# Where TensorE adds the pair of an earlier row block: between the own and the listed products

## The edit

The listed products become a function of their own, and the loop calls it behind the pair. For row block i the order on TensorE was own products of i, listed products of i, pair of i-2; it is now own products of i, pair of i-2, listed products of i. The pair's wait moves along with it. No other engine's program changes.

```diff
             def row_of_products(i):
                 pe.wait_ge(own_loaded, 16 * i + 16)
                 for c in range(CH):
                     pe.wait_ge(tile_evac, units * (i * CH) + (c + 1))
                     ins = block_products(a_block(HI, i, i), a_block(LO, i, i), UNIT, c, True, False)
                 ins.then_inc(own_used, 1)
+
+            def row_of_listed(i):
+
                 with pe.Fori(0, units) as g:
                     v = units * i + g
                     for b in range(UNIT):
...
             for i in range(KB + LAG):
                 if i < KB:
                     row_of_products(i)
                 if i >= LAG:
                     pe.wait_ge(x1_ready, units * (i - LAG + 1))
                     aggregate(4, x1_pair, [i - LAG])
+                if i < KB:
+                    row_of_listed(i)
```

## The program it belongs to

```python
S = laplacian(adj)                       # A * dinv[:, None] * dinv[None, :]
S = eye + t[0] * S + t[1] * (S @ S)
S = laplacian(S)
S = S * (rank(-S, axis=-1) < 4)          # the four best of each row
x = layernorm(x + (S @ x) @ W.T + b)     # layer 0: gives x1
Ax = adj @ x                             # layer 1
x = layernorm(x + 1.0 - 0.1 * x - 0.01 * sum(x * Ax, axis=1))
# layers 2 and 3: adj @ x, a small product with a weight, a norm
```

## Where the time went without the edit

| what | before |
|---|---|
| median time of three runs | 560.53 us |
| time of the profiled execution | 565.04 us |
| span of its trace | 563.3 us |
| mean granted clock of TensorE | 0.961 |
| TensorE matmul busy | 415.2 us (74%) |
| VectorE busy | 390.8 us (69%) |
| GpSimd busy | 199.7 us (35%) |
| DMA, moved in all | 115.35 MB |
| chain that ended last: DVE, DMA, issue, PE, POOL, ACT | 29%, 19%, 18%, 13%, 10%, 7% |

### Profiler output for the unedited kernel

One profiled execution on the slowest core, in us unless ns is written; L12 is line 12 of the kernel. 1 busy time (PEld: TensorE's weight loads), 2 busy tenths in 40 slices (PEclk: granted clock), 3 DMA queues, 4 the chain that ended last, 5 costly groups with the idle time before them and its releaser, 6 DMA issues.

```text
span 563.3 us, 14300 instructions
## 1 busy us (share of the span) xinstructions
PE 415.2 (74%) x5420; PEld 282.1 (50%) x5420; DVE 390.8 (69%) x847; ACT 183.8 (33%) x320; POOL 199.7 (35%) x224
## 2 busy tenths in 40 slices
PE   2854455545577549999989998899999763696883
PEld 2754354445577514444444444445444333595883
DVE  3765788778779790677757677677777585647755
ACT  5668788889165570001011101010011100110112
POOL 1010000000200704577777777677777722000000
PEclk9999999999999999999999999999999995599797
DMA  8775888885400605988898888788888700000001
GB/s 221 223 250 215 280 269 244 267 266 219 150 3 3 236 24 190 338 321 312 299 362 327 313 312 334 278 315 318 308 310 343 266 9 12 1 3 3 2 3 39
DMA packets 27567, 115.35 MB, mean 205 GB/s; under 512 B 12240, under 2 KB 12368, under 8 KB 14544
## 3 DMA queue, kind: packets, MB, share of 16 engines
q0 software_dynamic: 13312, 61.75, 29.2%
q1 hardware_dynamic: 14208, 52.89, 29.0%
HBM read 108.46 MB, written 17.83 MB: 224 GB/s over the span
## 4 chain that ended last, share of the span: by engine, by line
DVE 29%; DMA 19%; issue 18%; PE 13%; POOL 10%; ACT 7%; SPq 1%; DVEq 1%; POOLq 1%; ACTq 0%
DMA slots<-adj 8%; DMA listed_f<-adjT,picks 6%; POOL gathered L443 4%; DMA gathered<-xw,gather_idx 4%; PE bank L1059 3%; POOL listed_f L420 3%; POOL slots L429 3%; PE bank L1061 3%; PE bank L1060 3%; DVE row L660 2%; DVE row L781 2%; DVE next_best L868 2%; DVE slots L656 2%; ACT row L536 2%; DVE row L859 2%
## 5 line engine op out<-in xcount | busy, mean ns | idle before, releaser
L1072 PE MATMUL bank<-ident,slots 128*128 128x128 f16 x512 | 60.4, 312 | 65.6 <-ACT slots L479 49.3
L1059 PE MATMUL bank<-slots,listed 128*128 128x512 f16 x256 | 97.0, 379 | 0.0
L1060 PE MATMUL bank<-slots,listed 128*128 128x512 f16 x256 | 97.0, 379 | 0.0
L1061 PE MATMUL bank<-slots,listed 128*128 128x512 f16 x256 | 97.0, 379 | 0.0
L1072 PEld LDWEIGHTS bank<-ident,slots 128*128 128x128 f16 x512 | 52.0, 146 | 70.6 <-ACT slots L479 43.3
L1059 PE MATMUL bank<-slots,at 128*128 128x64 f16 (+1 forms) x576 | 75.9, 220 | 12.9 <-DVE row L859 7.5
L429 POOL DMA_INDIRECT slots<-r_pairs,picks x64 | 65.0, 1016 | 31.0 <-issue 19.7
L1060 PE MATMUL bank<-slots,at 128*128 128x64 f16 (+1 forms) x576 | 75.7, 220 | 0.0
L1061 PE MATMUL bank<-slots,at 128*128 128x64 f16 (+1 forms) x576 | 75.6, 220 | 0.0
L420 POOL DMA_INDIRECT listed_f<-adjT,picks x64 | 62.4, 976 | 20.4 <-issue 14.6
L1059 PEld LDWEIGHTS bank<-slots,at 128*128 128x128 f16 x576 | 53.8, 101 | 25.6 <-DVE row L859 17.0
(11 more groups left out here) (184 smaller groups left out, 854.4 us busy)
## 6 DMA issues: line engine op xcount, KB each, us to landing
slots<-adj SPq DMA_DIRECT2D x16, 1024.0 KB, 6.8
slots<-r_pairs SPq DMA_DIRECT2D x16, 1024.0 KB
r_pairs<-slots SPq DMA_DIRECT2D x8, 1024.0 KB, 8.7
r_pairs<-row SPq DMA_DIRECT2D x8, 1024.0 KB, 8.7
listed_f<-adjT,picks POOLq DMA_INDIRECT x64, 3.1
slots<-r_pairs,picks POOLq DMA_INDIRECT x64
gathered<-xw,gather_idx POOLq DMA_INDIRECT x60
g_bc<-xT SPq DMA_DIRECT2D x1, 512.0 KB, 10.6
```

The lines of the kernel that those rows point to most:

```text
L1059: nc.tensor.matmul(acc, lhs_hi, rhs_hi, start=start, stop=False, skip_group_check=skip)
L1060: nc.tensor.matmul(acc, lhs_hi, rhs_lo, start=False, stop=False, skip_group_check=skip)
L1061: return nc.tensor.matmul(acc, lhs_lo, rhs_hi, start=False, stop=stop, skip_group_check=skip)
L1072: ins = nc.tensor.transpose(banks[t][:, :].bitcast(F16)[:, bass.ts(k, P)], nat[u][:, part, bass.ts(h * KB // 2 + k, P)], ident16[:, :])
```

## Measured

Run time went up by 31.5%.

The change made the kernel slower: 737.36 us (median of four runs, 735.95 to 738.80) against 561.12 us before in the same comparison, a ratio of 1.3147 with a 95% interval of 1.3092 to 1.3203. The profiled execution took 735.95 us with a span of 734.2 us, against 565.04 and 563.3 before.

The account below looks back on a forecast made before the run. Bound by row gathers, VectorE's work and TensorE's products; release 12.5, pair 1.4, listed 10.3, clock 1.3 and 1 make 26.5 us a row against 15.25; 14 times 11.25 is 157, less 2: 715 us (682 to 742).

Parts of the forecast that it names:

- the pair's features come just when the listed products end: On TensorE before the change: the pair started at 316.33, held by VectorE's finish over at 316.28, its chain almost all hidden.
- 14 row blocks turn from overlapped to serial: Listed products would wait for VectorE's finish in each row block with a pair: 26.5 us a row against 15.25.
- The time from the end of the listed products to the release of the next pair: VectorE's chain standing serially ahead of the pair in each row: estimated 12.5 us, from 14.0 us before.
- VectorE, no longer late, would scale three of four banks beside the last listed products: In VectorE's scaling: three of four scalings overlap the listed products, taking its 14.0 us to 12.5 us.
- The clock: TensorE after idling some 10 us: 1.3 us more for the pair, 1 us for first listed products; without it about 684.
- The end of the row blocks: After the last row block: 2 us less, as VectorE is no longer late for the last row.
- the row before: Row time of the kernel before the change, taken as 15.25 us from two rows between scalings at 302.27 and 332.77.
- The way to the other side: VectorE finishes by the own products' end, gathers pace rows at 15.25 us, about 560 us total; chance within 0.5% 0.02.

## Review

### Why the prediction was right, and where a term was off

The main cause of the measured outcome is the wait for the pair's features, put ahead of the listed products. The features of row block i-2 are finished some 14.3 us after the listed products of block i-1 end, so TensorE, which takes its program in order, stood idle for 11.5 us in each of 14 row blocks (160.5 us in all), with the listed columns of the coming row split about 10 us before it went on (438.6 against 448.7 us in one row). With the pair of the block three back in the same place, whose features are already there, the kernel took 564.9 us; with only the wait and 3 of the 48 products left ahead, it took 730.1 us. The order of the products costs about 4 us; the wait in front of the long run costs the rest.

Point by point:

- That the pair's features come just when the listed products end, so that the old place hid VectorE's chain, held. Before, TensorE waited 0.6 to 2.0 us for the features at most rows; after, 11.0 to 12.8.
- That 14 row blocks turn from overlapped to serial held: the distance from pair to pair went from 15.67 to 27.98 us. The forecast had 15.25 and 26.5, a growth of 11.25 us for a measured 12.31. Before, GpSimd's issuing of a row's twelve gathers filled 15.4 us of the row; after, GpSimd stands still for 12 to 17 us in each of 13 rows.
- The time from the end of the listed products to the release of the next pair was the mis-sized term: forecast 12.5 us, measured 14.3 on average (27.98 less the 2.55 us of the pair and the 11.1 of the listed products). The step that failed was that VectorE, no longer late, would scale three of four banks beside the last listed products and so shorten its 14.0 us. In the changed kernel the first scaling began at 432.87, 0.4 us before the listed products ended at 433.3 (0.1 to 0.5 us before in 13 of 14 rows, behind it in one): it stood behind a split of listed columns, whose gather had come late in its turn. And an early VectorE would not have helped: with its splits moved behind the finish, the scaling began 1.7 us before that end and the kernel took 740.8 us, because the finish then waited 56.5 us in all for the gathers of the four chosen rows. What was left out of the sum is that this release has two chains of nearly equal length, VectorE's and that of the gathers. GpSimd's gathers of the chosen rows stand behind its gather into the last slot, which has to wait until the listed products are done with that slot: in one row of 15.4 us the last slot's gather starts 1.0 us behind the listed products, the last chosen row is issued 5.1 us later, lands after another 5.3, and the finish takes 3.9. This chain is read from the traces; no run changed GpSimd's order. 1.8 us in 14 rows is 25 us.
- The clock was forecast to cost 1.3 us on the pair and about 1 us on the first listed products in each row. It fell as forecast; the pair took 2.55 us in place of 1.4, the listed products 11.1 in place of 10.3. The 1.3 us came out a little high as 2.74 us runs to the end of the last product, and 1.4 only to the start of what follows. With 44 products that the output does not use added to keep TensorE busy in the gap, the clock stayed at 1.00 in 12 of the 14 rows and the time fell by 22.0 us to 715.3, 1.6 us a row for 2.3 forecast. The Trainium skill, "TensorE: Matmul & The Clock Gate", section "HAM oscillation — how this bites in real kernels", describes a tile loop in which the waits between short bursts of products let the clock fall again in each turn; the trace agrees: 0.50 in the last 6.3 us of one gap, and 0.50 in the 5 us of products behind it (448.7 to 453.7).
- The end of the row blocks was forecast 2 us shorter. From the 14th pair to the last it became 11.9 us longer, but that holds the last of the 14 serial listed runs; with the 0.9 us that the first pair came earlier, it is 1.3 us less than a 14th row of growth would be.
- Together: the release was 25 us too small; against it the pair and the listed products at the low clock were 0.3 us a row too large (5 us), and the row before was taken as 15.25 us where the mean is 15.67, which made the growth 6 us too large. So the errors cancelled in part; that leaves some 15 us, and the end adds 1. The two profiled executions differ by 170.9 us, the medians by 176.2, for 155 forecast: the remaining 5 us are that the profiled execution of before was 4 us above its median, and that of after 1 us below.
- The way to the other side, that an earlier VectorE would have the features ready by the end of the own products and leave the row at 15.25 us, was far off: the release is 14.3 us and would have had to be 3.

### What to carry to other kernels

An engine that takes its program in order turns a wait into a wait for all that stands behind it, so a small consumer with a late operand belongs behind the longest independent run, or takes an older operand: here one row block of age was worth 172 us of 737. Before moving a wait, read when its semaphore comes against when the engine gets there, in both places. And where a release is the last of two chains of like length, the estimate is taken from the longer one, and shortening the other gains nothing.

### What the runs showed that was not expected

While the rows of `adj` are read and transposed, the granted clock reads 1.00 in the trace of before and 0.50 in that of after, though the programs are the same there. The windows of before, then of after, and below each a group of 16 products of that stretch:

```profile
50.00:100.00 50.00, 26.97 (x304) 24.63 (x304) 40.47 (x51) 41.26 (x38) 0.00 (x0) 1.00 0.78 241
57.37 1.89 PE L1072 MATMUL bank<-ident,slots 128*128 128x128 f16 x16 [1.45 <-DVE slots L656]
```

```profile
50.00:100.00 50.00, 26.97 (x304) 24.63 (x304) 40.55 (x51) 41.44 (x38) 0.00 (x0) 0.50 0.81 254
57.54 1.89 PE L1072 MATMUL bank<-ident,slots 128*128 128x128 f16 x16 [1.45 <-DVE slots L656]
```

This does not mean that the products ran alike at both levels. Where the clock of that stage was on record as 1.00, as for a moment in the kernel with the wait ahead and 45 products behind, 16 products took 1.07 us:

```profile
33.80:34.80 1.00, 0.95 (x18) 0.96 (x19) 0.57 (x4) 1.00 (x2) 0.00 (x0) 1.00 0.38 81
33.85 1.07 PE L1072 MATMUL bank<-ident,slots 128*128 128x128 f16 x16 [1.68 <-ACT slots L479]
```

So the 1.89 us are those of the low level in both kernels. The trace of before holds no clock record ahead of 215 us, and where there is none the view reads 1.00. The mean clock of that execution, 0.961, is too high for the same reason: eleven of twelve later executions of the kernel before had 0.786 to 0.807 and one 0.957, all at 558.7 to 563.3 us. Before a clock is compared between two executions, the pace of like products is to be compared with it. The row blocks lie behind 215 us, so the clocks read there are not touched by this.
